# Edge sorting in a graph network kernel: row totals by a direct reduction, partition sums first in TensorE's queue, the running count behind the padding positions

### Which function is being tuned?

```python
def reference(x, src, dst, edge_attr_32, edge_attr_4, ...):
    edge_index = jnp.stack([src, dst])
    edge_index_t = jnp.stack([src, dst], axis=1)
    x = _layernorm(x + _L0_gnn_ref(x, edge_index_t, W, b, a))
    x = _layernorm(x + _L1_gnn_ref(x, edge_attr_4, edge_attr_32, edge_index, ...))
    return x

# layer 0: attention
    e = exp(leaky_relu(s_node[src] + t_node[dst], 0.1))
    results = segment_sum(e[:, None] * emb[dst], src, N) / segment_sum(e, src, N)[:, None]

# layer 1: per edge a weight from its attributes, summed over src
    w = ssp(edge_attr @ W_f1) @ W_f2 * (ssp(s0 @ W_s1) @ W_s2)
    ...
    out = segment_sum(edge_feat, edge_dst, N)
```

### Which lines change?

The row totals are summed from oh10 by one reduction instead of being taken from the ends of the running count. TensorE does the two sums over partitions ahead of the first turn and product of the edge network, and waits for the weights of that network only behind them. The running count and what needs it (prev, off, paired) is formed behind the padding positions; off takes one instruction where it took two, and the link on prev's memset is gone. No other function is touched.

```diff
--- before.py
+++ after.py
@@ -254,33 +254,23 @@
                                         iota[0:EP, 0:NB].unsqueeze(2).to_broadcast([EP, NB, EC]), ALU.is_equal))
                 v.wait_ge(pool_c, 11)
 
-                link(v, v.tensor_tensor_scan(inc[:, :, :].rearrange("p b c -> p (b c)"),
-                                             ones[0:EP, 0:1].to_broadcast([EP, NB * EC]),
-                                             oh10[:, :, :].rearrange("p b c -> p (b c)"), 0.0, ALU.mult, ALU.add))
-                link(v, v.memset(prev[:, 0:1], 0.0))
-                link(v, v.tensor_copy(prev[:, 1:NB], inc[:, 0:NB - 1, EC - 1]))
-                link(v, v.tensor_tensor(rowtot[:, :], inc[:, :, EC - 1], prev[:, :], ALU.subtract))
-                v.sem_inc(rowtot_ready, 1)
+                v.tensor_reduce(rowtot[:, :], oh10[:, :, :], AX.X, ALU.add).then_inc(rowtot_ready, 1)
 
                 v.tensor_scalar(loc_i[:, 0:NS], si[:, 0, 0:NS], P - 1, None, ALU.bitwise_and)
                 v.tensor_scalar(pad_k[:, :], iota[:, 0:PADC], float(P), pcol[:, 0:1], ALU.mult, ALU.add)
                 v.wait_ge(base_ready, 1)
 
-                v.tensor_scalar(off[:, :], ps[0:EP, 4, 0:NB], -1.0, None, ALU.add)
                 link(v, v.tensor_scalar(nti[:, 0, :], ps[:, 3, 0:NB], float(P - 1), None, ALU.add))
                 link(v, v.tensor_scalar(nti[:, 0, :], nti[:, 0, :], 7, None, ALU.arith_shift_right))
-                v.tensor_tensor(off[:, :], off[:, :], prev[:, :], ALU.subtract)
                 link(v, v.tensor_scalar(nti[:, 1, :], nti[:, 0, :], 1, None, ALU.arith_shift_right))
                 link(v, v.tensor_copy(ntf[:, :, :], nti[:, :, :]))
                 v.tensor_tensor_scan(tincl[:, :], ones10[:, :], ntf[:, 0, :], 0.0, ALU.mult, ALU.add)
-                v.scalar_tensor_tensor(paired[:, :], ntf[:, 1, :], float(GE), off[:, :], ALU.mult, ALU.subtract)
                 v.scalar_tensor_tensor(pad_cnt[:, :], ntf[:, 0, :], float(P), ps[:, 3, 0:NB], ALU.mult, ALU.subtract)
                 link(v, v.tensor_tensor_scan(gincl[:, :], ones10[:, :], ntf[:, 1, :], 0.0, ALU.mult, ALU.add))
                 v.tensor_scalar(jump[:, :], tincl[:, :], -float(P), float(P * NT), ALU.mult, ALU.add)
                 v.tensor_tensor_scan(pad_cum[:, :], ones10[:, :], pad_cnt[:, :], 0.0, ALU.mult, ALU.add)
                 v.scalar_tensor_tensor(pad_step[:, :], ntf[:, 1, :], -2.0, ntf[:, 0, :], ALU.mult, ALU.add)
                 link(v, v.tensor_tensor(start[:, :], gincl[:, :], ntf[:, 1, :], ALU.subtract))
-                link(v, v.scalar_tensor_tensor(off[:, :], start[:, :], float(GE), off[:, :], ALU.mult, ALU.add))
 
 
                 v.tensor_tensor(pad_off[:, 0:NB], pad_step[:, :], jump[:, :], ALU.mult)
@@ -297,6 +287,15 @@
                 v.tensor_scalar(pad_i[:, 1, :], pad_i[:, 0, :], 7, None, ALU.arith_shift_right)
                 link(v, v.tensor_scalar(pad_i[:, 2, :], pad_i[:, 0, :], P - 1, None, ALU.bitwise_and))
                 v.scalar_tensor_tensor(pad_pos[:, :], pad_i[:, 2, :], float(NT), pad_i[:, 1, :], ALU.mult, ALU.add).then_inc(pads_ready, 1)
+
+                link(v, v.tensor_tensor_scan(inc[:, :, :].rearrange("p b c -> p (b c)"),
+                                             ones[0:EP, 0:1].to_broadcast([EP, NB * EC]),
+                                             oh10[:, :, :].rearrange("p b c -> p (b c)"), 0.0, ALU.mult, ALU.add))
+                v.memset(prev[:, 0:1], 0.0)
+                link(v, v.tensor_copy(prev[:, 1:NB], inc[:, 0:NB - 1, EC - 1]))
+                link(v, v.scalar_tensor_tensor(off[:, :], ps[0:EP, 4, 0:NB], -1.0, prev[:, :], ALU.add, ALU.subtract))
+                link(v, v.scalar_tensor_tensor(paired[:, :], ntf[:, 1, :], float(GE), off[:, :], ALU.mult, ALU.subtract))
+                link(v, v.scalar_tensor_tensor(off[:, :], start[:, :], float(GE), off[:, :], ALU.mult, ALU.add))
 
                 def hidden_out(b):
 
@@ -571,7 +570,6 @@
             @block.tensor
             def _(pe):
                 pe.wait_ge(pool_c, 11)
-                pe.wait_ge(in_f, 64)
 
                 def hidden_turn(b):
 
@@ -632,11 +630,12 @@
                         mm = pe.matmul(ps[:, 0, :], xsT[:, P * c:P * c + P], W_sb[:, c, :], start=(c == 0), stop=(c == 3))
                     mm.then_inc(xw_ready, 1)
 
-                hidden_turn(0)
-                hidden_mul(0)
                 pe.wait_ge(rowtot_ready, 1)
                 pe.matmul(ps[:, 3, 0:NB], ones[0:EP, :], rowtot[:, :], start=True, stop=True)
                 pe.matmul(ps[0:EP, 4, 0:NB], below[0:EP, 0:EP], rowtot[:, :], start=True, stop=True).then_inc(base_ready, 1)
+                pe.wait_ge(in_f, 64)
+                hidden_turn(0)
+                hidden_mul(0)
                 pe.wait_ge(in_f2, 64)
                 for b in range(NBATCH):
                     more = b + 1 < NBATCH
```

### Where does the old version spend its time?

The page is one execution under the profiler, slowest core; times in us unless marked ns, Lnnn a source line. Parts: engine busy times, 40 slices in busy tenths (PEclk is TensorE's granted clock), DMA queues, the critical chain, the costliest instruction groups (busy, mean ns, idle before and its releaser), DMA issues. The chain is left out here.

```text
span 1146.1 us, 22684 instructions
## 1 busy us (share of the span) xinstructions
PE 928.5 (81%) x5515; PEld 602.7 (53%) x5516; DVE 870.5 (76%) x2261; ACT 473.9 (41%) x1431; POOL 735.5 (64%) x776
## 2 busy tenths in 40 slices
PE   3656688519999998687599999999999999999863
PEld 1123233105455554476366666666666666666643
DVE  6765544317777777784499899998999999999867
ACT  2343434203233332275344545545455454555520
POOL 3777777757777776000577777777777777777710
PEclk9676989859999999799699999999999999999996
DMA  9545566647777777012887788888888788888602
GB/s 337 218 193 199 219 238 240 236 142 216 215 213 213 213 214 200 3 65 91 264 256 240 244 244 242 249 238 239 248 236 245 236 252 243 240 242 247 191 1 92
DMA packets 130321, 239.33 MB, mean 209 GB/s; under 512 B 58069, under 2 KB 70907, under 8 KB 130141
## 3 DMA queue, kind: packets, MB, share of 16 engines
q0 software_dynamic: 39840, 164.07, 42.8%
q1 hardware_dynamic: 90044, 74.39, 23.0%
q10 hardware_dynamic: 384, 0.28, 0.1%
HBM read 184.55 MB, written 54.12 MB: 208 GB/s over the span
## 5 line engine op out<-in xcount | busy, mean ns | idle before, releaser
L889 PE MATMUL ps<-ring,aw 128*128 128x512 f32 x332 | 186.6, 650 | 19.4 <-DVE aw L837 14.0
L1251 POOL DMA_INDIRECT ring<-tab_d,ed x166 | 160.6, 967 | 64.8 <-issue 27.6
L806 POOL DMA_INDIRECT ring<-xt_d,ed x166 | 157.8, 950 | 59.6 <-issue 38.7
L484 POOL DMA_INDIRECT slots_d<-stage,stage_pos x157 | 156.9, 999 | 47.9 <-issue 46.3
L1293 PE MATMUL ps<-oh,mm_sb 128*128 128x128 f32 x1328 | 184.0, 281 | 4.5 <-DVE acc L1421 4.5
L1261 POOL TENSOR_TENSOR dot<-ring,ed 128x768 f32<-128x768 f32 x83 | 122.0, 1470 | 92.3 <-issue 71.2
L1293 PEld LDWEIGHTS ps<-oh,mm_sb 128*128 128x128 f32 x1328 | 161.0, 191 | 20.7 <-issue 13.7
L1347 ACT ACTIVATE ohs<-oh,ed 128x128 f32<-128x128 f32 x498 | 161.4, 388 | 2.1 <-DVE oh L1444 2.1
L1295 PE MATMUL ps<-ohs,mm_sb 128*128 128x384 f32 x332 | 134.6, 487 | 0.0
L598 PE MATMUL ps<-wf,x 32*128 32x512 f32 x320 | 69.8, 820 | 59.1 <-ACT stage L526 45.0
L1355 ACT ACTIVATE ipT<-ps 128x256 f32<-128x256 f32 x83 | 31.8, 383 | 192.6 <-PE ps L1278 192.6
(11 more groups left out here) (235 smaller groups left out, 1756.3 us busy)
## 6 DMA issues: line engine op xcount, KB each, us to landing
ef<-slots_d SPq DMA_DIRECT2D x83, 512.0 KB, 4.4
ilb<-f_d SPq DMA_DIRECT2D x83, 128.0 KB, 3.8
tab_d<-tabrow SPq DMA_DIRECT2D x5, 896.0 KB, 3.6
ed<-slots_d SPq DMA_DIRECT2D x166, 8.0 KB, 3.3
ring<-xt_d,ed POOLq DMA_INDIRECT x166, 3.8
ring<-tab_d,ed POOLq DMA_INDIRECT x166, 4.8
xt_d<-x SPq DMA_DIRECT2D x10, 257.0 KB, 3.2
out<-outrow SPq DMA_DIRECT2D x5, 512.0 KB, 2.8
```

The costliest lines, as they stand in the source:

```text
L484: g.indirect_dma_start(slots_d[:, :], bass.IndirectOffsetOnAxis(ap=stage_pos[:, q, k:k + 1], axis=0), stage[:, q, k, :], None).then_inc(sc ...
L806: gp.indirect_dma_start(xg[:, c, k, :], None, xt_d[:, :], bass.IndirectOffsetOnAxis(ap=ed[:, c, k, JD:JD + 1].bitcast(I32), axis=0))\
L889: pe.matmul(ps[:, 2 * u, :], aw[:, r, k, :], xg[:, c, k, 0:D], start=(alone or k == 0), stop=(alone or k == 1))
L1251: gp.indirect_dma_start(xj[:, r, k, :], None, tab_d[:, :], bass.IndirectOffsetOnAxis(ap=ed[:, c, k, JD:JD + 1].bitcast(I32), axis=0))\
```

### How long did it take before?

| | before |
| --- | --- |
| median of 3 runs | 1145.2 us (1144.97 to 1147.05) |
| profiled execution | 1147.83 us, span 1146.1 us |
| busy: TensorE, VectorE, ScalarE, GpSimd | 928.5, 870.5, 473.9, 735.5 us |
| edge column writes of GpSimd | 157, the last one issued at 236.41 us |
| first transfer of sweep 1 | issued at 244.08 us |

### What happened to the run time?

New time over old: 0.9958, so close to no change.

| | before | after |
| --- | --- | --- |
| median (range), 12 runs each | 1146.88 us (1144.78 to 1152.14) | 1142.68 us (1138.67 to 1147.20) |
| profiled execution, span | 1147.83 us, 1146.1 us | 1142.07 us, 1140.3 us |
| first padding write starts | 21.20 us | 14.43 us |
| first row write starts | 32.93 us | 28.27 us |
| last row write starts | 236.41 us | 231.4 us |

The ratio after to before is 0.9958, 95% interval 0.9937 to 0.9978: 4.8 us faster (2.5 to 7.2). It is estimated over all the runs; the two medians as such lie 4.2 us apart. The forecast of 1139.9 us started from the 1145.2 us of three runs; 0.9958 of that is 1140.4 us, inside the forecast range. Over 12 runs the kernel before had a median of 1146.88 us, and the changed kernel's own median, 1142.68 us, lies 0.4 us above the upper end of the range.

A forecast was written before the change was run, and what follows sets the result against it. GpSimd's writes to slots_d were taken to set the end: pads 6.0 us earlier, less a 0.7 us stall, gave 1145.2 - 5.3 = 1139.9 us, range 1138.0 to 1142.3; faster 0.88, same 0.09, slower 0.03.

The forecast's parts named there:

- GpSimd's writes set the end of this stage, and both sweeps follow it: GpSimd's writes to slots_d: 157 row writes fill 204.8 us, hardly ever waiting for data; earlier pad_pos moves all 166 and the end.
- The path to the padding positions: Row totals through TensorE's sums to pad_pos: VectorE resumes near 9.95 us, pad_pos at 14.2, GpSimd at 15.2, 6.0 us earlier.
- The chain behind it: VectorE from its restart to pad_pos: 4.6 us before the change, to lose about 0.4 us of offset steps.
- the step to GpSimd: From finished padding positions to the first padding write: 0.97 us before the change; forecast from 14.2 to 15.2 us.
- The smaller risk: The new reduce of the row totals may run at the scan's pace, 1.6 us less gain; no chance of its own.
- The cost of the postponed scan: Scan and offsets behind the pads, 3.43 + 0.8 us: staging starts only some 1.5 us earlier, covered at first by the pads.
- A stall of 0.7 us at the seventeenth row write: GpSimd's seventeenth row write: wanted at 47.7 us, data ready about 48.3, a stall of some 0.7 us.
- The sum: Whole kernel: 6.0 us earlier pads less the 0.7 us stall leave 5.3 us, from 1145.2 to 1139.9 us.
- The other side: Staging falls behind at the start and later, GpSimd's transfers collide with first loads; time near 1147 us; slower 0.03.

### Why was the prediction right, and where its steps were not?

The main cause of the outcome: the sums over partitions no longer stand in TensorE's queue behind the edge network's first turn, which waits for weights until 11.1 us. Timeline of the kernel before, where the row totals were ready at 10.28 us and their sums began only at 14.72:

```profile
11.08 1.09 PE L581 MATMUL ps<-ident,x 128*128 128x128 f32 x4 [11.08 <-DMA x<-W_f]
...
12.86 2.07 PE L587 MATMUL ps<-x 128*128 128x512 f32 x2 [0.69 <-ACT x L508]
13.87 0.34 PEld L638 LDWEIGHTS ps<-rowtot,ones 128*128 128x128 f32 x1 [0.52 <-issue]
14.72 0.44 PE L638 MATMUL ps<-rowtot,ones 128*128 128x10 f32 x2
```

With that move alone (totals still taken from the scan) the last of GpSimd's writes started at 231.5 us, against 236.4 before and 231.4 with the whole change, and the time was 0.9934 and, in a second measurement, 0.9965 of the kernel before; the whole change measured 0.9958 and 0.9953. The other part alone (totals by the reduction, the scan behind the padding positions, TensorE's queue as before) moved the last write to 238.3 us, 1.9 us later than before, and measured 1.0002. On top of the move in the queue the reduction started the padding writes 2.7 us earlier still (14.43 us against 17.10), but the scan that it put beside them took 2.1 us of that back.

- **GpSimd's writes set the end of this stage, and both sweeps follow it: right.** The forecast said that all 166 writes and the end move with pad_pos. Nine more padding writes, put into the changed kernel ahead of the rows, shifted the first row write by 11.4 us and the last by 10.9 us, and where the whole change measured 0.9958 and 0.9953 of the kernel before, this one measured 1.0041.
- **The path to the padding positions: right in its parts, a little short in its sum.** The reduction was put at 1.8 us and took 1.79. VectorE was to resume at 9.95 us; it did at 9.29, because from the end of the totals to VectorE's restart it took 9.29 - 8.11 = 1.2 us. The forecast had taken 1.7 us, from the weight load at 13.87 us in the kernel before; that load ran ahead, while TensorE was at the product of 12.86 us, which ended at 14.93. (Its own terms, 8.1 + 1.7, give 9.8 and not 9.95; it gave no reason for the rest.) The chain behind it took 4.17 us (4.2 forecast) and the step to GpSimd 0.97 us (0.97). Padding writes started 6.8 us earlier, not 6.0. The smaller risk that it named, a reduction at the scan's pace, did not come either.
- **The cost of the postponed scan: the step that failed.** The forecast charged the scan of 3.42 us to the staging alone and took the padding writes behind it as unaffected. In fact the first padding write ran beside the scan and lasted 3.38 us instead of 1.30, which took 2.1 of the 6.8 us away. With the scan's constant operand moved to PSUM and all else alike, it lasted 1.21 us. The trace before the change held a hint: a write of GpSimd that began beside a short VectorE operation on two SBUF tensors took 1.38 us there, not 0.96 (the rows are in the last section).
- **A stall of 0.7 us at the seventeenth row write: did not occur.** The forecast placed that write by an average of 1.3 us an issue, 53.7 us in the kernel before; it really stood at 55.06 us there. And the staging came 2.5 us earlier (49.18 to 46.64), not 1.5; the forecast's own terms (20.23 - 14.2 - 3.43 - 0.8) give 1.8 us, and the positions came 0.7 us earlier than it had put them (13.46 against 14.2). In the changed kernel the write went out at 49.79 us with data complete at 47.32. In the kernel with the scan's constant operand in PSUM, whose writes were 2.2 us further ahead, the stall appeared: GpSimd waited 2.07 us there instead of 0.30. The row of 55.06 us, from the kernel before:

```profile
55.06 0.96 POOL L484 DMA_INDIRECT slots_d<-stage,stage_pos  x1 [0.30 <-issue]
```

- **The sum: close by luck, through errors that cancel.** The path was 0.8 us better than forecast, the stall of 0.7 us did not come, and the 2.1 us of the long write were missing. Forecast -6.0 + 0.7 = -5.3 us; measured -6.8 at the pads, +2.1 for the long write, -4.7 at the first row write, -5.0 at the last, and 4.8 us (2.5 to 7.2) in the time. The time is too coarse to tell 4.7 from 5.3 us; the positions do.
- **The other side, the gain eaten by late staging and by collisions with the loads, near 1147 us: it did not come.** There was a collision, but with the scan and not with the loads, and it cost 2.1 us once.

The time alone would not have settled this. Behind the last row write, the rest of the span took 908.9 us (the whole change, in both of its profiles), 909.7 us (before), and 912.6 to 914.9 us in the five other profiles, none of which alters anything there. Such 6 us are more than the gain; the position of the last write, 0.1 and 0.7 us apart in two profiles of the same kernel, shows what a change in this stage does. Most of the rest's variation lies in sweep 1, the stage behind the sorting: from its first transfer to the first of sweep 2 it took 300.0, 300.8 and 301.7 us in the three short profiles and 303.6 to 304.8 us in the five long ones. The granted TensorE clock from 240 to 300 us behind that first transfer averaged 0.955 to 0.985 of full speed in the three and 0.925 to 0.945 in the five. Whole executions show the same tie: of 22 of the kernel before, the four with a mean clock of 0.915 to 0.918 took 1151.1 to 1152.2 us, the two with 0.929 and 0.931 took 1144.7 us. What makes the clock differ from one execution to the next is not shown.

### What carries over to other kernels?

When a chain crosses engines, look first at what stands ahead of its instruction in the other engine's queue: two tiny matrix products stood behind work that waited for a load, and moving them ahead of it alone brought VectorE on 4.1 us earlier and was nearly the whole gain. When you push a long VectorE operation off a path, ask what it will now run beside: with two SBUF tensors the scan held up GpSimd's indirect write until it ended. And place the n-th item of a paced queue by its own row in the trace, not by an average.

### What did the runs show of the hardware?

- A VectorE operation with two f32 tensors in SBUF holds up an indirect write that GpSimd is forming. The write begun at 14.43 us ended at 17.81 us, 1.0 us behind the end of the scan (16.80), and one write takes 0.96 us. The Trainium skill, page "SBUF — State Buffer", section "SBUF: two separate sides", says that VectorE and GpSimd share a port pair; whichever starts first, a VectorE operation with two SBUF inputs (against a GpSimd operation that reads SBUF) or the GpSimd operation, holds it exclusively for its whole instruction. The trace agrees with the part on VectorE: with one of the two operands in PSUM the write took 1.21 us. That the port pair is what holds the write is the page's account; the runs show which operand matters. The same shows later, with another operation. Timeline of the changed kernel:

```profile
40.26 1.63 DVE L306 TENSOR_TENSOR inc<-inc,oh 128x1410 f32<-128x1410 f32 x1
...
41.08 1.63 POOL L483 DMA_INDIRECT slots_d<-stage,stage_pos  x1 [0.30 <-issue]
```

  The write ends 0.82 us behind the tensor operation (42.71 against 41.89), and the write takes 0.67 us more than the usual 0.96. Short operations do it too, as the kernel before shows. Here the write ends 0.84 us behind the operation:

```profile
50.51 0.69 DVE L349 SCALAR_TENSOR_TENSOR junk<-W_sb,a_bc 128x512 f32<-128x512 f32 x1
50.66 1.38 POOL L484 DMA_INDIRECT slots_d<-stage,stage_pos  x1 [0.30 <-issue]
```

  Beside an operation of the same length that reads one operand from PSUM, a write kept its 0.96 us (changed kernel):

```profile
49.49 0.69 DVE L343 TENSOR_TENSOR stage<-ps,ring 128x512 f32<-128x512 f32 x1 [0.42 <-PE ps L596]
49.79 0.96 POOL L483 DMA_INDIRECT slots_d<-stage,stage_pos  x1 [0.30 <-issue]
```

  In a row of ten such operations of 0.29 us each the picture is mixed: three writes of the changed kernel beside them took 0.96 to 1.04 us, but in the kernel before one that began near their end took 1.63 us. When a write gets through between short operations is not shown.
- The scan took 3.42 us for 1570 elements, the same with its constant operand in PSUM; the reduction over the same 1570 contiguous values took 1.79 us, like a two-tensor comparison of that size. The Trainium skill, page "VectorE: DVE Perf Modes", section "Rules for kernel authors", calls tensor_reduce the slowest VectorE operation; here it took about half of the scan.
- From a finished operand to the start of a GpSimd write that waits for it took about 1.0 to 1.3 us (13.46 to 14.43 in the changed kernel, and 47.48 to 48.78 in the one with the scan's constant operand in PSUM), where a write that waits for nothing starts 0.30 us behind the last.
